# First stage of an attention and expert kernel: fp32 transposes, split behind them, first maxima among the last tiles

**Profiler page.** The page is one execution under the profiler, slowest core; times in us unless marked ns, Lnnn a source line. Parts: engine busy times, 40 slices in busy tenths (PEclk is TensorE's granted clock), DMA queues, the critical chain, the costliest instruction groups (busy, mean ns, idle before and its releaser), DMA issues. The chain is left out here.

```text
span 824.7 us, 16288 instructions
## 1 busy us (share of the span) xinstructions
PE 732.0 (89%) x5784; PEld 358.8 (44%) x5784; DVE 535.9 (65%) x860; ACT 445.2 (54%) x855; POOL 440.9 (53%) x416
## 2 busy tenths in 40 slices
PE   2457999999999999999985889989999999999997
PEld 1321222222222222222234656656666666666664
DVE  8978999999999999999946684432332323233233
ACT  3543888888888888888883422213333333333331
POOL 5645999999989999998800016702222222222220
PEclk9999999999999999999997889999999999999999
DMA  7585445455545554444356017734444534444436
GB/s 255 150 228 166 127 137 132 142 138 147 145 129 145 134 150 132 136 133 136 97 167 236 27 43 279 269 118 82 85 77 87 95 78 78 92 89 78 80 50 254
DMA packets 85867, 109.76 MB, mean 133 GB/s; under 512 B 42040, under 2 KB 53880, under 8 KB 85744
## 3 DMA queue, kind: packets, MB, share of 16 engines
q1 hardware_dynamic: 67552, 58.71, 26.2%
q0 software_dynamic: 17664, 49.77, 23.0%
q10 hardware_dynamic: 576, 0.26, 0.1%
HBM read 62.81 MB, written 48.91 MB: 135 GB/s over the span
## 5 line engine op out<-in xcount | busy, mean ns | idle before, releaser
L444 DVE TENSOR_REDUCE nmax<-psM 128x2 f32<-128x1024 f32 x256 | 300.8, 1220 | 22.6 <-PE psM L330 22.4
L541 ACT ACTIVATE pr<-psS 128x512 f32<-128x512 f32 x512 | 276.1, 592 | 68.9 <-PE psS L353 66.4
L364 PE MATMUL psO<-pr,va 128*32 128x256 f32 x2048 | 164.3, 392 | 9.0 <-ACT ot L557 8.1
L863 POOL DMA_INDIRECT sum_scratch<-yo,num x39 | 60.7, 1557 | 204.8 <-ACT yo L1031 174.5
L925 PE MATMUL psH<-W,xh 128*128 (+1 forms) x440 | 136.3, 317 | 1.5 <-ACT xh L1007 1.3
L925 PE MATMUL psU<-W,xh 128*128 (+1 forms) x440 | 136.2, 317 | 0.0
L330 PE MATMUL psM<-ks,qs 48*128 48x512 f16 x512 | 107.4, 400 | 27.7 <-DVE yo L458 20.1
L1091 DVE SCALAR_TENSOR_TENSOR gg<-psU,gg 128x352 f32<-128x352 f32 x55 | 28.8, 524 | 139.0 <-ACT gg L1013 139.0
L1013 ACT ACTIVATE gg<-psH 128x352 f32<-128x352 f32 x55 | 25.5, 463 | 159.4 <-PE psU L925 159.4
L353 PE MATMUL psS<-qs,ks 49*128 49x512 f16 x512 | 105.8, 387 | 0.0
L951 PE MATMUL psY<-W,gh 128*128 (+1 forms) x330 | 99.2, 382 | 3.0 <-issue 1.8
(11 more groups left out here) (140 smaller groups left out, 884.1 us busy)
## 6 DMA issues: line engine op xcount, KB each, us to landing
wst<-in_L_ffn_w_dram POOLq DMA_DIRECT2D x32, 352.0 KB, 3.6
slots_in_scratch<-zrow POOLq DMA_DIRECT2D x32, 322.5 KB, 4.8
xt<-slots_in_scratch SPq DMA_DIRECT2D x39, 258.0 KB, 3.0
q_scratch<-W SPq DMA_DIRECT2D x24, 256.0 KB
qs<-q_scratch SPq DMA_DIRECT2D x64, 96.0 KB, 2.5
xr<-sum_scratch SPq DMA_DIRECT2D x20, 256.0 KB, 5.0
W<-in_x_dram SPq DMA_DIRECT2D x16, 256.0 KB, 8.3
yo<-in_x_dram SPq DMA_DIRECT2D x32, 128.0 KB, 2.9
```

The source lines that it names most:

```text
L364: last = nc.tensor.matmul(psO[32 * g:32 * g + 32, cols], va[:, u // UN * ST + t, k * VW:k * VW + 32], pr[:, t % 2, g, cols], start=(t == 0 ...
L444: nc.vector.tensor_reduce(to, psM[:, at % 2], AX.X, ALU.max, negate=True).then_inc(s_mfree, 1)
L541: nc.scalar.activation(pr[:, t % 2, g], psS[at % 3][:], ACT.Exp, scale=SCALE / Q_SCALE).then_inc(s_sfree, 1)
L863: nc.gpsimd.indirect_dma_start(out=sum_d, out_offset=bass.IndirectOffsetOnAxis(ap=num[:, r % 4].bitcast(U32), axis=0), in_=yo[:, (K_ROUTED ...
```

**Starting point.**

| what | value |
|---|---|
| median of 3 runs | 826.32 us (826.07 to 827.25) |
| the profiled execution, its time | 826.46 us |
| its span | 824.7 us |
| mean granted clock | 0.983 |
| PE busy | 732.0 us (89%) |
| DVE busy | 535.9 us (65%) |
| ACT busy | 445.2 us (54%) |
| POOL busy | 440.9 us (53%) |

**Computes.**

```python
def _L0_xattn_ref(q, k, v):        # 32 query heads, 8 key heads, D = 16
    qh = q.reshape(b, s, KVH, G, D).transpose(0, 2, 3, 1, 4)
    kh = k.reshape(b, s, KVH, D).transpose(0, 2, 1, 3)
    vh = v.reshape(b, s, KVH, D).transpose(0, 2, 1, 3)
    scores = jnp.einsum('bkgsd,bktd->bkgst', qh, kh) * scale
    attn = jax.nn.softmax(scores, axis=-1) / DROPOUT
    out = jnp.einsum('bkgst,bktd->bkgsd', attn, vh)
    return out.transpose(0, 3, 1, 2, 4).reshape(b, s, E)
...
x = x + _L0_xattn_ref(_layernorm(x, axis=-1), ctx_512, ctx_512)
x = x + _L0_ffn_ref(_layernorm(x, axis=-1), ...)   # sigmoid gate, top 2 of 8 experts, and a shared expert
```

**Modification.** The transposes now take the fp32 tile itself. ScalarE normalises (scale and shift from VectorE), TensorE makes five fp32 transposes, ScalarE copies the result to the staging tile as fp16 (high part), and VectorE subtracts that from the fp32 result in PSUM for the low part. GpSimd keeps only the copies of the context to va. VectorE's statistics run three tiles ahead, and the shift one tile ahead. From the twelfth tile on, three maxima follow each tile's low part on VectorE, and the last four come behind the last tile; the gate weights are turned and split ahead of the first maximum. PSUM is divided anew, so that the transposes and the maxima have banks of their own.

```diff
@@ -130,16 +130,15 @@
 
             xin = early(0, NT * D, F32).rearrange("p (n d) -> p n d", d=D)
             xc = early(0, NT * XC, F32).rearrange("p (n d) -> p n d", d=XC)
-            part = early(0, 4 * NPART * XC, F16).rearrange("p (i a d) -> p i a d", i=4, a=NPART)
             stage = early(1, B * NPART * BLK * S, F16).rearrange("p (b a k s) -> p b a k s", b=B, a=NPART, k=BLK)
 
-            identh = early(0, P, F16)
             bst = sb(st, "bst", [P, 5, 6], F32)
             mv = sb(st, "mv", [P, 4, 2], F32)
             eps = sb(st, "eps", [P, 1], F32)
             warm = sb(st, "warm", [P, 1], F32)
             sdev_a = sb(st, "sdev", [P, 4], F32)
             rstd = sb(st, "rstd", [P, 4], F32)
+            shift = sb(st, "shift", [P, 4], F32)
 
             qs = sb(st, "qs", [P, NSLOT, HALF, S], F16)
             ks = sb(st, "ks", [P, NSLOT, S], F16)
@@ -159,18 +158,18 @@
             flat_va = va[:, 0:NT - ST].rearrange("p n c -> p (n c)")
             flat_wst = wst[:].rearrange("p i c -> p (i c)")
             pre = [flat_va[:, i * D:(i + 1) * D] for i in range(3)] + [flat_wst[:, i * D:(i + 1) * D] for i in range(2)]
-            psS = [pb(st, f"psS{i}", [P, S], F32) for i in range(3)]
+            psSO = pb(st, "psSO", [P, 4, S], F32)
+            psS = [psSO[:, i] for i in range(3)]
+            psO = psSO[:, 3]
             psM = pb(st, "psM", [P, 2, 2, S], F32)
-            psO = pb(st, "psO", [P, S], F32)
-            psG = psO[:, 0:DC * E].rearrange("p (c e) -> p c e", e=E)
-            psT = psM[:].rearrange("p i a s -> p (i a s)").bitcast(F16).rearrange("p (i a k s) -> p i a k s", i=2, a=2, s=P)
+            psG = psM[:, 1, 1, 0:DC * E].rearrange("p (c e) -> p c e", e=E)
+            psT = psSO[:].rearrange("p (i a) s -> p i (a s)", i=2)[:, :, 0:XC].rearrange("p i (k s) -> p i k s", s=P)
 
             s_id = sem(st, "a_ident")
             s_in = [sem(st, f"a_in{i}") for i in range(NT)]
             s_cin = [sem(st, f"a_cin{i}") for i in range(B)]
             s_bst, s_mv, s_sdev, s_rstd, s_xn = (sem(st, f"a_{n}") for n in ("bst", "mv", "sdev", "rstd", "xn"))
-            s_part = [sem(st, f"a_part{i}") for i in range(NPART)]
-            s_turned = [sem(st, f"a_turned{i}") for i in range(NPART)]
+            s_shift, s_turned = sem(st, "a_shift"), sem(st, "a_turned")
             s_evac = [sem(st, f"a_evac{i}") for i in range(NPART)]
             s_stored = [sem(st, f"a_stored{i}") for i in range(B)]
             s_ks, s_va = sem(st, "b_ks"), sem(st, "b_va")
@@ -218,6 +217,13 @@
                         if t == 2 and h == 0 and u >= 1:
                             m_item("out", u - 1)
             m_item("out", UNITS - 1)
+
+            FIRST_MAX = 11
+
+            def early_max(n):
+                first = 3 * (n - FIRST_MAX)
+                items = [(u, t, h) for u in range(2) for t in range(ST) for h in range(HALF)]
+                return items[max(first, 0):max(first + 3, 0)] if n < NT - 1 else items[max(first, 0):]
 
             def rows_of(h):
                 return slice(64 * h, 64 * h + KR)
@@ -311,13 +317,15 @@
 
                 @block.tensor
                 def _(pe):
-                    def turn(n, a):
-                        pe.wait_ge(s_part[a], n + 1)
+                    def turn(n):
+                        pe.wait_ge(s_xn, n + 1)
+                        if n % ST == 0:
+                            pe.wait_ge(s_cin[n // ST], 16 * ST if n < ST else 16)
                         if n >= 2:
-                            pe.wait_ge(s_evac[a], n - 1)
+                            pe.wait_ge(s_evac[1], n - 1)
                         for k in range(BLK):
-                            last = nc.tensor.transpose(psT[:, n % 2, a, k], part[:, n % 4, a, k * P:(k + 1) * P], identh[:])
-                        last.then_inc(s_turned[a], 1)
+                            last = nc.tensor.transpose(psT[:, n % 2, k], xc[:, n, k * P:(k + 1) * P], identf[:])
+                        last.then_inc(s_turned, 1)
 
                     def max_scores(u, t, h):
                         n, at = u % NSLOT, m_at["max", u, t, h]
@@ -325,6 +333,8 @@
                             pe.wait_ge(s_load[n], LOADS * (u // NSLOT + 1))
                         if at >= 2:
                             pe.wait_ge(s_mfree, at - 1)
+                        if at == 1:
+                            pe.wait_ge(s_gwf, 1)
                         for i in range(2):
                             r = rows_of(i)
                             mm = nc.tensor.matmul(psM[:, at % 2, i], qs[r, n, h, t * P:(t + 1) * P], ks[r, n], start=True, stop=True)
@@ -367,24 +377,23 @@
                         if half:
                             last.then_inc(s_pv, 1)
 
-                    pe.wait_ge(s_id, 5)
+                    pe.wait_ge(s_id, 3)
                     for n in range(NT):
-                        for a in range(NPART):
-                            turn(n, a)
-                    pe.wait_ge(s_gw, 16)
-                    for c in range(DC):
-                        last = nc.tensor.transpose(psG[:, c], gw[:, c * P:(c + 1) * P], identf[0:E, 0:E])
-                    last.then_inc(s_gT2, 1)
+                        turn(n)
+                        if n == FIRST_MAX - 1:
+                            pe.wait_ge(s_gw, 16)
+                            for c in range(DC):
+                                last = nc.tensor.transpose(psG[:, c], gw[:, c * P:(c + 1) * P], identf[0:E, 0:E])
+                            last.then_inc(s_gT2, 1)
+                        if n < NT - 1:
+                            for item in early_max(n):
+                                max_scores(*item)
                     for a in range(NPART):
                         pe.wait_ge(s_evac[a], NT)
-                    for u in range(2):
-                        for t in range(ST):
-                            for h in range(HALF):
-                                max_scores(u, t, h)
-                        if u == 0:
-                            turn_max(0)
+                    turn_max(0)
+                    for item in early_max(NT - 1):
+                        max_scores(*item)
                     pe.wait_ge(s_va, NT + 1)
-                    pe.wait_ge(s_gwf, 1)
                     for i in range(STEPS):
                         u, t = i // ST, i % ST
                         if t == 0:
@@ -418,22 +427,23 @@
                     def aggregate(n):
                         dve.wait_ge(s_bst, n + 1)
                         if n >= 4:
+                            dve.wait_ge(s_shift, n - 3)
+                        nc.vector.bn_aggr(mv[:, n % 4], bst[:, n % 4]).then_inc(s_mv, 1)
+
+                    def shift_of(n):
+                        dve.wait_ge(s_sdev, n + 1)
+                        if n >= 4:
                             dve.wait_ge(s_xn, n - 3)
-                        nc.vector.bn_aggr(mv[:, n % 4], bst[:, n % 4]).then_inc(s_mv, 1)
-
-                    def norm(n):
-                        dve.wait_ge(s_sdev, n + 1)
                         nc.vector.reciprocal(rstd[:, n % 4:n % 4 + 1], sdev_a[:, n % 4:n % 4 + 1]).then_inc(s_rstd, 1)
                         dve.wait_ge(s_rstd, n + 1)
-                        src = xin[:, n].rearrange("p (u g f) -> p u f g", g=G, f=HD)
-                        dst = xc[:, n, 0:D].rearrange("p (u f g) -> p u f g", g=G, f=HD)
-                        nc.vector.tensor_scalar(dst, src, mv[:, n % 4, 0:1], rstd[:, n % 4:n % 4 + 1],
-                                                ALU.subtract, ALU.mult).then_inc(s_xn, 1)
-
-                    def evac(n):
+                        nc.vector.scalar_tensor_tensor(shift[:, n % 4:n % 4 + 1], mv[:, n % 4, 0:1], -1.0,
+                                                       rstd[:, n % 4:n % 4 + 1], ALU.mult, ALU.mult).then_inc(s_shift, 1)
+
+                    def low_part(n):
                         b, t = n // ST, n % ST
-                        dve.wait_ge(s_turned[0], n + 1)
-                        nc.vector.tensor_copy(stage[:, b, 0, :, t * P:(t + 1) * P], psT[:, n % 2, 0, 0:BLK]).then_inc(s_evac[0], 1)
+                        dve.wait_ge(s_evac[0], n + 1)
+                        nc.vector.tensor_tensor(stage[:, b, 1, :, t * P:(t + 1) * P], psT[:, n % 2],
+                                                stage[:, b, 0, :, t * P:(t + 1) * P], ALU.subtract).then_inc(s_evac[1], 1)
 
                     def maximum(u, t, h):
                         at = m_at["max", u, t, h]
@@ -457,32 +467,38 @@
                         dve.wait_ge(s_x[u % 2], 16 * (u // 2 + 1))
                         nc.vector.tensor_tensor(to, to, o[:, :, :, 0:HD], ALU.add).then_inc(s_mfree, 1)
 
+                    def split_gate():
+                        dve.wait_ge(s_gT2, 1)
+                        nc.vector.tensor_scalar_mul(gwf[:], psG, W_SCALE).then_inc(s_gwf, 1)
+                        dve.wait_ge(s_gwf, 1)
```

(78 more changed lines are left out.)

**Estimate beforehand.** The prediction took VectorE to pace the first stage, but the maxima row behind all stores to limit the gain: scores from 72.99 to near 67.8 us, so 826.3 - 5.2 = 821.1 us, between 815 and 825.

**After the run.** The kernel now needs 0.9% less time.

| | before | after |
|---|---|---|
| median | 826.2 us (824.5 to 827.25, 4 runs) | 818.23 us (816.32 to 820.02, 4 runs) |
| span of the profiled execution | 824.7 us | 814.5 us |
| first scores of the attention start | 72.99 us | 65.25 us |
| expert stage's first load (xr) is issued | 435.21 us | 427.42 us |

The ratio is 0.991 (95% interval 0.9891 to 0.9928), so the change gives 8.0 us. The scores start 7.74 us earlier and the expert stage's first load comes 7.79 us earlier: the gain is made before the first scores and carried through the attention unchanged. The profiled execution after is the shortest of its four, so its span differs by more (10.2 us) than the medians (8.0 us): some 2.4 us of that lie behind the expert stage's first load.

What follows compares the result with a forecast made beforehand.

Steps and rivals of the forecast that it cites:

- VectorE sets the pace, and it saves some 15 us: First stage: VectorE's cost per tile falls from about 2.97 to about 2.0 us, saving some 15 us over 16 tiles.
- ScalarE stays below VectorE at about 1.7 us a tile: First stage: ScalarE's deviation, normalisation and copy take about 1.7 us a tile, below VectorE's about 2.0 us.
- The row behind all stores takes half of the gain: Before the attention: unit 0's scores wait for its maxima row, sent after all stores; only 5.2 us reaches the end.
- The stores of batches 1 to 3 take 24.6 us as before: SyncE's stores before the row: issued without a pause for some 24.6 us, set by the transfers and unchanged.
- They begin about 2.5 us earlier: Stores of batches 1 to 3: start about 2.5 us earlier because the fourth tile is ready sooner.
- The row lands and the scores begin some 4.4 us after it is issued: Start of attention: row issued near 63.4 us behind a backlog, landing near 67.5 us; scores begin near 67.8 us.
- the forecast -5.2: Whole kernel: the predicted change in time, 826.3 - 5.2 = 821.1 us, with scores moving from 72.99 to near 67.8 us.
- The attention keeps its pace: Attention behind the first scores: runs as fast as before, so the 5.2 us passes through to the total.
- The slower rival: End of first stage: mixed maxima wait for unit 0's loads, delaying last stores and row; about 829 us, slower chance 0.05.

**Why the prediction was right, and which terms were off.**

The main cause of the 8.0 us: VectorE no longer normalises, beside a GpSimd subtraction that is gone too. The first stage's tile falls from 2.97 to 1.90 us, the 16 first maxima end at 59.43 us, and the attention's first scores start 7.74 us earlier (72.99 to 65.25 us). VectorE's own gain is about twice that: a run of eight maxima took 9.14 us before, so the second eight, begun at 65.65 us, ended near 74.8 us, 15.4 us later than now. The other half is lost in a new wait. The scores need the row of unit 0's maxima, SyncE sends that row only behind the stores of batches 1 to 3, and TensorE stands 7.42 us until it lands.

The forecast took the normalisation as 1.53 us of VectorE's work. It took 0.71 to 0.78 us in the 4 tiles where no GpSimd subtraction was running when it began (or only the last 0.1 us of one), and 1.70 to 1.81 us in the other 12. Counted with 0.72 us, VectorE's own work would have fallen by only 0.2 us a tile (0.72 and 0.46 us off it, 0.82 and 0.17 us on it). So most of the 1.07 us a tile may come from the two engines no longer working side by side, and taking GpSimd's subtraction away alone might have given much of it. That is worked out from the rows; no run parts the two.

- **"VectorE sets the pace, and it saves some 15 us": right in size, by whichever of these two.** The subtraction was put at 0.85 us and took 0.82 us, the shift at 0.15 us and took 0.17 us, the end of the maxima at 59 us and came at 59.43 us.
- **"ScalarE stays below VectorE at about 1.7 us a tile": wrong.** Its normalisation took 1.29 us, and from 20 to 30 us it was busy 10.00 us in 10. ScalarE, not VectorE, then set the tile, and it came out at 1.90 us only because the two engines are nearly equal. With the normalisation written in plain order it took 0.81 us and the tile 1.81 us, and the one run took 819.78 us, inside the spread of the changed kernel (816.32 to 820.02 us). The error cost the forecast nothing, because the start of the attention did not hang on it, which was luck.
- **"The row behind all stores takes half of the gain": right, and shown by experiment.** With the row sent ahead of batch 3's stores the first scores started at 57.34 us instead of 65.25 us. With all maxima put back behind the last tile the kernel took 817.84 us and the scores started at 64.96 us, as in the changed kernel. So mixing the maxima among the last tiles gives nothing as the kernel stands; the gain comes from the rest of the change.
- **"The stores of batches 1 to 3 take 24.6 us as before": right.** They took 24.6 us (37.46 to 62.04 us). In three variants of the changed kernel, which also send the row behind all stores, they took 24.2, 25.7 and 25.7 us, so the agreement is closer than this span repeats. I had said that the transfers set this span; no run parted them from the time that SyncE needs to issue the 27 DMAs, so that stays open.
- **"They begin about 2.5 us earlier": too small, the mis-sized term.** They began 3.87 us earlier. The first batch was ready and its first load released 2.27 us earlier (31.91 to 29.64 us), as forecast; the 16 loads and one transfer of x between them went out in 7.82 us instead of 9.42 us, which I had not counted; no run shows why they went faster.
- **"The row lands and the scores begin some 4.4 us after it is issued": too long.** It took 3.21 us (62.04 to 65.25 us), and 3.2 to 4.1 us in those three variants. I had put the row behind the whole backlog of stores, as the last store before had landed 3.7 us after the row's issue began. The last store landed 3.4 us after it here too (65.41 us), so the row came no later than that store. These two terms are the 2.5 us between the forecast -5.2 and the measured -7.74 us.
- **"The attention keeps its pace": right here, by a narrow margin.** The expert stage's first load came 7.79 us earlier. But GpSimd ended its last weight piece at 406.56 us, and SyncE asked for what waits on it at 408.18 us. When the row was moved so that the attention began another 7.91 us earlier, SyncE waited 8.2 us for GpSimd, and only 2.04 us came through to the expert stage's first load, for 814.39 us. With GpSimd's work cut by 10 scaled copies as well, 811.46 us were reached, against 820.82 us with the same cut and the row in its old place (where the scores started 1.7 us later than in the changed kernel, for a cause that stays open). The forecast did not look at that second limit, and was lucky in it: a gain above some 1.6 us more would have met it.
- **The slower rival, last tiles held up by loads of unit 0, did not come.** TensorE waited 0.20 us for a load ahead of the first maximum, at 32.99 us. The maxima themselves were nearer to it: they held the last tile's high part back until 52.89 us, 0.84 us before SyncE reached its store at 53.73 us.

**What to carry to other kernels.**

When an engine's work is taken off the path, read the next limit from the issuing engine's program order: a small transfer that much depends on can stand behind large stores that nothing needs yet, and then a saving of 15 us shows as 8. Look also at what else must be finished by the time the earlier stage ends (here GpSimd's weights, 1.6 us away). A part of a change that only moves work into a gap is worth testing alone: the mixed maxima gave nothing here, and with the row moved they brought the first scores 2.3 us forward without a difference in the time that the runs could tell.

**What the runs showed of the hardware.**

ScalarE's normalisation of 128 x 512 fp32 took 1.29 us when it wrote every fourth word, and 0.81 us when it wrote plain columns, with the same reading order in both, so the way of writing alone made 0.48 us. The Trainium skill's page "ScalarE: Activation LUTs", section "What ACT_TABLE_LOAD costs", gives an ACTIVATE 186 ns, 0.833 ns a column and about 93 ns for each operand that is a column of values, by which this one, with two of them, is estimated at 0.80 us. The plain run's 0.81 us agrees; the strided 1.29 us doesn't.

The normalisation that the change took from VectorE had cost it about 1.80 us in 12 of the 16 tiles, beside a GpSimd subtraction, and 0.72 us where none was running when it began. These lines of the timeline before show both cases:

```profile
45.22 1.40 POOL L607 TENSOR_TENSOR W<-W 128x640 f16<-128x640 f32 x1 [0.96 <-ACT W L528]
45.26 1.80 DVE L430 TENSOR_SCALAR W<-W,mv,rstd 128x512 f32<-128x512 f32 x1
...
47.64 0.72 DVE L430 TENSOR_SCALAR W<-W,mv,rstd 128x512 f32<-128x512 f32 x1
```

The slow one ends 0.44 us after GpSimd's does, as if most of it had waited. The Trainium skill's page "SBUF — State Buffer", section "SBUF: two separate sides", says that a GpSimd instruction and a VectorE instruction that uses both of its ports, or has two inputs in SBUF, take turns on one shared pair of ports, and that whichever starts first keeps it for its whole length while the other blocks. These rows agree in that the normalisation ends behind the subtraction; the 0.44 us left there are less than the 0.72 us that it takes alone, so they don't show it blocked from its very start, and which ports it used no row shows. No run here took GpSimd's subtraction away alone. The change removed both at once, and with them, in those 12 tiles, 1.08 us that the normalisation's own work doesn't account for.
